# Moving Wo's softmax division from POOL to DVE, with batched new values and paced V gathers

### What is the reference?

```python
q, k, v = (einsum('bsd,ed->bse', x, W) for W in (Wq, Wk, Wv))   # 32 query heads, 8 key/value heads, D = 128
q, k = rope(rmsnorm(q)), rope(rmsnorm(k))
k_all, v_all = concat(cache[block_table], new)                   # 512 cached keys + 32 new ones per sequence
probs = softmax(where(valid, q @ k_all.T * SCALE, -1e30))
o = probs @ v_all                                                # per head
x = x + einsum('bse,de->bsd', o.reshape(B, S, HQ * D), Wo)
```

### What was edited?

In Wo's stage DVE divides each head itself, two heads ahead of the low parts, and POOL divides only head 0. The new columns of both halves of a sequence are transposed together into `pt_ps[0]`, copied by one ACT instruction, and their eight products run together once in eight slots; `o_ps` holds both halves of a sequence in 256 columns of each bank, and DVE copies it out in two parts of two banks. The last sequence keeps the halves apart. The first 16 V gathers on POOL each wait for a V projection unit. The high and low parts of Wo's first head are made before the last slots end.

```diff
-        new_ps = o_ps[:, PER - 1, P:2 * P]
+        new_ps = pt_ps[0][:, 0:HALVES * P]
...
                 for j in range(NCH):
+                        pool.wait_ge(s_square, QK_UNITS + (b * HALVES + f) * NCH + j + 1)
                         gather(b, f, j)
...
-            for n in range(1, HEADS):                 # POOL
-                head(0, n)
-            with pool.Fori(1, HK // 2) as i:
-                for n in range(HEADS):
-                    head(i, n)
...
+                    b, alone = TB * t + (n - 2) // HK, last_of_all(t, n - 2)      # ACT
+                    if n % HK == 1 or n % PER == 1 and alone:
+                        half = slice(f, f + 1) if alone else slice(0, HALVES)
+                        act.wait_ge(s_nt, TP // PER * t + (n - 2) // PER + 1)
+                        if after_start(b):
+                            act.wait_ge(s_pvn, b)
+                        act.activation(new_t[:, half], new_ps.rearrange("p (f n) -> p f n", f=HALVES)[:, half],
+                                       ACT.Copy).then_inc(s_ntc, 1)
...
+                if n == TP - K_AHEAD:
+                    act.activation(wo_hi[:, 0], wo_raw[0][:, 0], ACT.Copy).then_inc(s_wohi, 1)
+                if n == TP:
+                    act.wait_ge(s_o_late, LATE)
+                    act.wait_ge(s_onorm, 2)
+                    act.activation(o_hi[:, 0]..., o_raw[0][:, :, 0:SEQ], ACT.Copy).then_inc(s_ohi, 1)
...
+                if n % HK == 0 and after_start(b):                               # PE, turn_probs
+                    pe.wait_ge(s_ntc, b)
...
-                        new_values((n - 3) % TP // PER, arrived)
+                    elif (n - 3) % HK == HK - 1:
+                        new_values(b, m, arrived, range(HALVES))
...
+            def divide(i, n):                                                    # DVE
+                if g == 0:
+                    dve.wait_ge(s_oin[c], 48 * (i + 1) + (16 if c == 0 else 0))
+                mine = o_raw[c][:, 0:NORMED, cols]
+                dve.tensor_tensor(mine, mine, inv_b[c][:, 0:NORMED, cols], ALU.mult).then_inc(s_onorm, 1)
...
+            divide(0, 1)
+            keep_last(1)
+            divide(0, 2)
+            for n in range(1, HEADS):
                 head(0, n)
+                divide(0, n + 2)
...
+            with dve.Fori(1, HK // 2 - 1) as i:
                 for n in range(HEADS):
                     head(i, n)
+                    divide(i, n + 2)
```

More of the change, by code:

```diff
@@ L352, in build @@
         s_olo = sem("s_olo")
+        s_wohi = sem("s_wohi")
         s_wo = sem("s_wo")
@@ L386, in build, with last_of_all @@
         FETCH_AT = (0, 1, 2, 4, 6, 7, 8, 10)
+        def last_of_all(t, n):
+            return isinstance(t, int) and TB * t + n // HK == NB - 1
         def last_sequence(t, n):
@@ L674, in new_columns @@
                     pool.wait_ge(s_o, k)
-                    pool.wait_ge(s_pvn, k)
+                    pool.wait_ge(s_pvn, TB * t + x // HALVES)
                 if after_start(k - 1):
@@ L742, in _ @@
                     late_group(x)
[L744 to L749, removed]
-            for n in range(1, HEADS):
-                head(0, n)
-            with pool.Fori(1, HK // 2) as i:
-                for n in range(HEADS):
-                    head(i, n)
             pool.wait_ge(s_olo, HQ)
@@ L899, in slot @@
                     act.activation(probs_t[:, n % 2], pt_ps[n % 2][:, :], ACT.Copy).then_inc(s_ptc, 1)
[L900 to L905, removed]
+                    b, alone = TB * t + (n - 2) // HK, last_of_all(t, n - 2)
+                    if n % HK == 1 or n % PER == 1 and alone:
+                        f = (n - 2) // PER % HALVES
+                        half = slice(f, f + 1) if alone else slice(0, HALVES)
[4 more added lines that the diff above has]
+                                       ACT.Copy).then_inc(s_ntc, 1)
                 if do_split:
@@ L926, in _ @@
                 slot(NT - 1, n, n < TP, n < TP - K_AHEAD)
+                if n == TP - K_AHEAD:
+                    act.wait_ge(s_qlo, 2 * NB)
+                    act.wait_ge(s_oin[0], 64)
+                    act.activation(wo_hi[:, 0], wo_raw[0][:, 0], ACT.Copy).then_inc(s_wohi, 1)
+                if n == TP:
+                    act.wait_ge(s_o_late, LATE)
+                    act.wait_ge(s_onorm, 2)
+                    act.activation(o_hi[:, 0].rearrange("d (b s) -> d b s", s=SEQ), o_raw[0][:, :, 0:SEQ], ACT.Copy)\
+                       .then_inc(s_ohi, 1)
             def head(i, n):
                 c, g, h = n // G, n % G, HEADS * i + n
-                if isinstance(h, int) and h == 0:
-                    act.wait_ge(s_o_late, LATE)
                 act.wait_ge(s_onorm, h + 2)
@@ L1073, in turn_probs @@
                     pe.wait_ge(s_ptc, p - 1)
+                b, alone = TB * ((p - n) // TP) + n // HK, last_of_all((p - n) // TP, n)
+                if n % HK == 0 and after_start(b):
+                    pe.wait_ge(s_ntc, b)
+                elif alone and n % PER == 0:
+                    pe.wait_ge(s_ntc, b + 1)
                 for j in range(NCH):
@@ L1077, in turn_probs, with turn_new @@
                 last.then_inc(s_pt, 1)
-            def turn_new(k, n):
+            def turn_new(k, p, f):
                 pe.wait_ge(s_newp, k + 1)
-                if after_start(k):
-                    pe.wait_ge(s_o, k)
-                pe.transpose(new_ps, new_p[:, n % 2].rearrange("p h s -> p (h s)"), ident)\
+                pe.wait_ge(s_ptc, p)
+                pe.transpose(new_ps[:, f * P:(f + 1) * P], new_p[:, f].rearrange("p h s -> p (h s)"), ident)\
                   .then_inc(s_nt, 1)
@@ L1088, in values, with new_values @@
                 f, h = n // PER % UNITS_KEPT, n % PER
+                cols = slice(f % HALVES * P, (f % HALVES + 1) * P)
                 if h == 0:
                     pe.wait_ge(s_v[f], 16 * NCH * arrived)
[L1091 to L1094, removed]
+                if h % 2 == 0 and f % HALVES == 0 and after_start(k):
+                    pe.wait_ge(s_o, k - 1 + h // 2)
+                if h == 0 and isinstance(k, int) and k == GROUPS - 1:
+                    pe.wait_ge(s_o, k)
                 pe.wait_ge(s_ptc, p + 1)
                 for j in range(NCH):
-                    last = pe.matmul(o_ps[:, h, 0:P], vt[:, f, j, h * D:(h + 1) * D],
-                                     probs_t[:, n % 2, j * P:(j + 1) * P], start=(j == 0), stop=False)
+                    last = pe.matmul(o_ps[:, h, cols], vt[:, f, j, h * D:(h + 1) * D],
+                                     probs_t[:, n % 2, j * P:(j + 1) * P], start=(j == 0 and f % HALVES == 0),
+                                     stop=False, skip_group_check=True)
                 last.then_inc(s_pv, 1)
-            def new_values(n, arrived):
-                c, f = n // HALVES % 2, n % HALVES
+            def new_values(b, n, arrived, halves):
+                c = n // HALVES % 2
+                pe.wait_ge(s_ntc, b + 1 + (halves[0] if len(halves) == 1 else 0))
                 if isinstance(arrived, int) and arrived == 1:
@@ L1107, in new_values @@
                     pe.wait_ge(s_vnew[c], 16 * (arrived - 1))
[L1108 to L1111, removed]
+                for f in halves:
+                    for h in range(PER):
+                        q = slice(SEQ * h, SEQ * h + SEQ)
+                        last = pe.matmul(o_ps[:, h, f * P:(f + 1) * P], vn[q, c, f, :], new_t[q, f, :], start=False,
+                                         stop=True, skip_group_check=True)
                 last.then_inc(s_pvn, 1)
@@ L1119, in slot @@
                     turn_probs(p - 2, n - 2)
-                    if (n - 2) % PER == PER - 1:
-                        turn_new(k + (n - 2) // PER, (n - 2) // PER)
+                    m = (n - 2) // PER
+                    if (n - 2) % PER == PER - 1 and last_of_all(t, n - 2):
+                        turn_new(k + m, p - 2, m % HALVES)
+                    elif (n - 2) % HK == HK - 1:
+                        for f in range(HALVES):
+                            turn_new(k + m - 1 + f, p - 2, f)
                 if do_values:
@@ L1124, in slot @@
                     values(p - 3, k + (n - 3) // PER, (n - 3) % TP, arrived)
-                    if (n - 3) % PER == PER - 1:
-                        new_values((n - 3) % TP // PER, arrived)
+                    b, m = TB * t + (n - 3) // HK, (n - 3) % TP // PER
+                    if (n - 3) % PER == PER - 1 and last_of_all(t, n - 3):
+                        new_values(b, m, arrived, (m % HALVES,))
+                    elif (n - 3) % HK == HK - 1:
+                        new_values(b, m, arrived, range(HALVES))
                 if isinstance(t, int) and t == NT - 1 and n == TURN_TOTALS:
@@ L1372, in split_q, with keep_o, keep_last @@
                                   ALU.subtract).then_inc(s_qlo, 1)
[L1374 to L1387, removed]
+            def keep_o(t, n, part):
```

(62 more changed lines are left out.)

### What did one profiled run look like?

One profiled execution on the slowest core, in us unless ns is written; L12 is line 12 of the kernel. 1 busy time (PEld: TensorE's weight loads), 2 busy tenths in 40 slices (PEclk: granted clock), 3 DMA queues, 4 the chain that ended last, 5 costly groups with the idle time before them and its releaser, 6 DMA issues.

```text
span 1217.6 us, 27691 instructions
## 1 busy us (share of the span) xinstructions
PE 1159.4 (95%) x7946; PEld 1009.8 (83%) x7946; DVE 857.2 (70%) x1865; ACT 818.7 (67%) x1835; POOL 727.7 (60%) x715
## 2 busy tenths in 40 slices
PE   2889999999989999999999999999999799999998
PEld 0466778888868999999999999999999777777775
DVE  5667888888714777787778778777778655654464
ACT  1366778888826888888888888888888622222320
POOL 0257678888850566676676676676677835543311
PEclk9899999999989999999999999999999999999999
DMA  8999846655594899989899989989895777877001
GB/s 335 405 403 355 323 148 197 178 179 169 170 321 106 279 314 326 333 293 329 296 332 295 330 288 322 303 289 326 300 314 184 247 244 249 283 221 219 5 1 69
DMA packets 216289, 312.95 MB, mean 257 GB/s; under 512 B 20420, under 2 KB 176836, under 8 KB 207108
## 3 DMA queue, kind: packets, MB, share of 16 engines
q1 hardware_dynamic: 189090, 224.34, 55.5%
q0 software_dynamic: 26240, 86.79, 21.0%
q10 hardware_dynamic: 866, 0.79, 0.2%
HBM read 265.57 MB, written 46.27 MB: 256 GB/s over the span
## 4 chain that ended last, share of the span: by engine, by line
PE 84%; DVE 4%; issue 4%; DMA 3%; SPq 2%; ACT 2%; POOL 1%; DVEq 0%; ACTq 0%; POOLq 0%
PE o_ps L1097 18%; PE proj_ps L997 18%; PE s_ps L1060 16%; PE acc L1151 12%; PE pt_ps L1075 9%; PE turn_ps L1009 3%; DMA w_sb<-w 2%; PE o_ps L1110 2%; PE l_ps L985 2%; PE acc L1190 2%; DVE wo_lo L1444 2%; SPq L448 1%; PE acc L1181 1%; PE acc L1205 1%; PE o_ps L1083 1%
## 5 line engine op out<-in xcount | busy, mean ns | idle before, releaser
L629 POOL DMA_INDIRECT vt<-vcache,v_now x256 | 293.4, 1146 | 69.4 <-issue 67.5
L1097 PE MATMUL o_ps<-probs_t,vt 128*128 128x128 f32 x2048 | 270.7, 275 | 1.4 <-issue 1.3
L1407 DVE CUSTOM_DVE_ANT_0 probs<-s_ps,mask 128x544 f32<-128x544 f32 x256 | 184.0, 719 | 110.3 <-issue 109.0
L1097 PEld LDWEIGHTS o_ps<-probs_t,vt 128*128 128x128 f32 x2048 | 248.9, 192 | 2.0 <-issue 2.0
L899 ACT ACTIVATE probs_t<-pt_ps 128x512 f32<-128x512 f32 x256 | 152.2, 594 | 72.6 <-PE pt_ps L1075 72.0
L917 ACT ACTIVATE probs<-probs,low 128x544 f32<-128x544 f32 x256 | 190.5, 744 | 0.7 <-DVE low L1407 0.7
L1362 DVE TENSOR_TENSOR k_lo<-kt,k_hi 128x544 fp32r<-128x544 f32 x256 | 188.4, 736 | 1.5 <-ACT k_hi L856 1.5
L639 POOL TENSOR_TENSOR straight<-straight,crossed 128x512 f32<-128x512 f32 x80 | 117.7, 1471 | 97.0 <-DVE sumsq L1328 96.6
L1060 PE MATMUL s_ps<-k_hi,q_hi 128*128 128x288 f32 (+1 forms) x512 | 169.3, 331 | 2.7 <-DVE low L1407 2.5
L856 ACT ACTIVATE k_hi<-kt 128x544 fp32r<-128x544 f32 x256 | 167.4, 655 | 0.0
L997 PE MATMUL proj_ps<-w_hi,x1t_hi 128*128 128x512 f32 x384 | 159.7, 416 | 8.1 <-ACT square L887 5.6
(11 more groups left out here) (130 smaller groups left out, 2308.6 us busy)
## 6 DMA issues: line engine op xcount, KB each, us to landing
kt<-kcache SPq DMA_DIRECT2D x512, 128.0 KB
w_sb<-w SPq DMA_DIRECT2D x33, 1024.0 KB, 11.0
w_raw<-wqkv SPq DMA_DIRECT2D x22, 1024.0 KB, 5.6
qk_scratch<-staged SPq DMA_DIRECT2D x80, 256.0 KB, 2.8
q_raw<-qk_scratch SPq DMA_DIRECT2D x32, 512.0 KB, 4.8
o_scratch<-o_sb POOLq DMA_DIRECT2D x30, 512.0 KB
inv_b<-inv_scratch SPq DMA_DIRECT2D x8, 1920.0 KB, 15.6
o_raw<-o_scratch SPq DMA_DIRECT2D x7, 2048.0 KB, 11.6
```

The source lines that it names most:

```text
L629: pool.indirect_dma_start(vt[:, k, j], None, vcache.rearrange("r (f n) -> (r f) n", f=HALVES), bass.IndirectOffsetOnAxis(ap=v_now[:, c, f ...
L1097: last = pe.matmul(o_ps[:, h, 0:P], vt[:, f, j, h * D:(h + 1) * D], probs_t[:, n % 2, j * P:(j + 1) * P], start=(j == 0), stop=False)
L1407: dve.tensor_tensor_reduce(probs[:, n % (2 * PER)], scores_ps, mask[:, n // HK % 2], -SCALE, 3e38, ALU.add, ALU.min, low[:, n % 4:n % 4 + 1])\
```

### What were the times without the change?

| | |
|---|---|
| median of 3 runs | 1216.79 us (1213.91 to 1217.77) |
| profiled execution | 1219.19 us, span 1217.6 us |
| granted clock of TensorE, mean | 0.989 |
| busy PE / DVE / ACT / POOL | 95% / 70% / 67% / 60% |
| PE busy in 420 to 920 us (attention loop) | 500.00 of 500 us |
| PE busy in 330 to 420 us | 82.09 of 90 us |
| PE busy in 970 to 1100 us (Wo) | 120.16 of 130 us |

### Did it help?

The kernel now needs 2.6% less time.

The changed kernel takes 1184.63 us (median of 4 runs, 1183.96 to 1186.08) against 1217.11 before (median of 4 runs; the median of 1216.79 given earlier is of three of them), a ratio of 0.974 (95% interval 0.972 to 0.9759).

What follows compares the result with a forecast made beforehand. PE was taken to bound the kernel at all three places the change acts; 6 us (attention loop) + 5 (V projections' end) + 11 (Wo's stage) = 22 us saved, giving 1195 us, range 1186 to 1206.

Steps and rivals of the forecast that it cites:

- the paced gathers: End of V projections: PE's single 5.6 us wait for ACT, behind a V store, mostly freed, 5 us.
- all three of its terms: Attention loop 6 us, end of the V projections 5 us, Wo's stage 11 us; 22 us in all.
- The low end of its range: Whole kernel: 1186 us, allowing for waits that the prediction counted as PE work.
- the first two terms: Wo's stage, 11 us from waits nearly all gone, and the attention loop, 6 us from one surcharge fewer per sequence.
- what slows DVE in Wo's stage: Wo's stage: DVE slow only while POOL divides; with the division DVE needs 3.1 us a head, below PE's 5.8.
- the size of Wo's waits: Wo's stage: PE waits 10.2 us for DVE's low part, longest 5.4; nearly all should go, 10 us.
- 1 us for the clock: Wo's first head: perhaps 1 us more saved by running at full clock.
- the price of a run of new products: Attention loop: scores after new-value products take 0.94 us against 0.75; paying this once per sequence saves about 6 us.
- surcharge: Attention loop: 0.19 us extra on scores behind new-value products, paid twice a sequence before, once with the batch.
- the early parts of head 0: Start of Wo's stage: making head 0's parts early removes PE's wait there, within the 10 us for Wo's waits.
- Way to slower: Wo's stage: loads that idle POOL 76.6 us delay in-order DVE's low parts; 30 us come back, 1225 us; slower 0.06.
- the feared case: Wo's stage: six load waits ahead of DVE's low parts each outlast its slack by 5 us, giving 1225 us.

### Why the prediction fell short

The main cause of the measured outcome: POOL's division slowed DVE, and DVE's low parts (what is left of `o` and `wo` when the high part is taken off) kept PE waiting in Wo's stage. Taking the division off POOL and preparing the first head early is worth 19.2 us together (1203.79 us with both put back against 1184.63; 17.3 to 17.8 in the traces of Wo's stage), and running the eight products with new values as one batch is worth 10.4 us (1195.05 us with the batch split in two). With the 1.2 us of the paced gathers that is 30.8 of the 32.5 us; the rest is no more than the kernels' runs differ among themselves. The forecast of 22 us had the right stages and in the main the right causes, and mis-sized all three of its terms: Wo's stage gave 17.8 us in the traces for 11, the attention loop 10.6 for 6, the paced gathers at most 3.7 for 5. The low end of its range allowed for waits counted as PE's work; that was the right kind of error, but the first two terms were short by 11 us together and the range allowed 9.

**Right: what slows DVE in Wo's stage.** The prediction held that DVE's low parts are slow only while POOL divides, and that with the division they would take DVE 3.1 us a head. They do: 1.23 + 0.68 + 1.15 us. With POOL made to multiply as much for nothing, DVE again took 2.27 us for the low part of wo and 2.80 for that of o, and the kernel 1190.06 us. In the kernel before, ACT waited for no head divided by POOL, so it was not late heads that PE waited for. The two engines seem to take turns: in a burst of four POOL multiplies in 10.09 us, three DVE instructions of 1.15, 1.23 and 0.68 us took 2.74, 2.80 and 2.27. The Trainium skill, SBUF — State Buffer, section Who interferes with whom, says that a DVE instruction with two SBUF inputs contends with a GpSimd (POOL) instruction that reads SBUF. The trace agrees: both low parts and the division read two tiles from SBUF, and 0.68 us became 2.75.

**Wrong: the size of Wo's waits.** The prediction took the 10.2 us that PE's matmuls wait for the low part of wo as all there is, with 1 us for the clock, 11 in all. The stage held 17.8 us in the two traces (5.6 before its first matmul, 12.2 in its heads), and the runs with both edits put back say 19.2. The failing step is reading that wait row as the loss. Of the 10.2, 5.4 was the start and only some 4.9 lay within the heads; the other 7.3 us of the 12.2 stood in no matmul's wait. Part of it is the clock. These are two heads of the kernel before that follow a wait, with an undisturbed one between them (stretch, its length, busy time of PE, its weight loads, DVE, ACT and POOL, granted clock, DMA share and GB/s):

```profile
974.97:982.29 7.32, 7.32 (x24) 5.86 (x25) 3.10 (x4) 0.00 (x0) 0.00 (x0) 0.75 0.82 321
1000.12:1005.67 5.55, 5.55 (x25) 4.54 (x24) 1.83 (x2) 1.58 (x2) 0.00 (x0) 1.00 1.27 314
1083.98:1091.22 7.24, 7.24 (x25) 5.75 (x25) 5.78 (x2) 0.00 (x0) 5.23 (x2) 0.76 0.13 17
```

PE is busy throughout in all three, yet the first and the third took 1.7 to 1.8 us more: after waits of 5.40 and 1.89 us PE ran part of them at the lower of its two levels (1.2 GHz against 2.4), so that the mean was 0.75 and 0.76. The forecast's 1 us for the clock of the first head was 1.7 (7.32 us against 5.66 after the change), and the second such head was not forecast. The remaining 4 us or so lie mostly in heads of 5.8 to 5.9 and of about 5.66 us, at a granted clock of 1.00, with a short wait or none. There the weight loads waited (10.9 us in 13 waits over the stage); that the modelled ends of the matmuls hid this gap is the likely reading, and no run tests it. Time from one head's first matmul to the next shows it all: 5.54 to 5.55 us for each head after the first now, 5.54 to 7.60 before.

**Wrong: the price of a run of new products.** The prediction counted only the surcharge on the scores behind such a run, 0.19 us a sequence, 6 us in all. The traces show 10.6 us, and the split batch 10.4. That surcharge went as forecast: it is paid once in eight slots now and not twice. Missing was a price that the run itself pays: four products take 0.43 us and eight 0.66, so that a second run costs 0.20 us beside the 0.15 to 0.19 on what follows. PE looked busy through all of it, so no wait row could show it. The Trainium skill, TensorEngine Tiling (Array Packing), section Key Properties, says that a change of tiling mode drains TensorE; these products use 32 rows where all others use 128, and the trace agrees so far that one run more costs about 0.35 us. Whether it is the draining that takes this time, no run here shows.

**Right in kind, too large: the paced gathers.** Forecast as 5 us, they are worth 1.2 us by the runs without the pacing (1185.81 us; the ranges overlap) and up to 3.7 in the traces. PE's wait for ACT falls from 5.6 to 2.8 us only. ACT waits for the stores of V rows as long as before in all, 10.6 us against 10.5; its longest single wait fell from 9.7 to 6.9.

**Right: the early parts of head 0, but not by themselves.** Making the parts of Wo's first head before the last slots end brings 2.3 us once POOL is idle (1186.88 us without it). With POOL dividing it brings 6 to 8 us (1203.79 without it, 1195.6 with; 6.1 in the traces of the two kernels), because then the wait that it removes is 5.5 us long, and the head behind that wait ran at a mean clock of 0.78.

**Way to slower, not taken.** DVE working in order behind the loads of `o_raw` and the inverses was the feared case, at 1225 us. DVE waited for such a load once, for 3.5 us, and the next head of PE still started on time: DVE divides two heads ahead and needs 3.1 of the 5.55 us of a head.

### What carries over to other kernels?

Price a stall by the time from one repeat of a stage to the next, not by the wait rows of the engine that stalls: matmul ends are modelled, weight loads wait beside the matmuls, and the clock can fall behind a wait. Here wait rows of 4.9 us within the heads stood for 12.2. Before giving elementwise work to a second engine, look at what the first does meanwhile: POOL's division made a low part of DVE up to 2.1 us longer, and the same work took DVE itself 1.15 us. Small matmuls of another shape were cheaper in one batch here, although PE looked fully busy either way.

### What did the runs show of the hardware?

- One DVE instruction of two operands (128x512) took 0.68 us beside an idle POOL and 2.27 to 2.75 beside a multiplying one, also when POOL worked on a tile that nobody else touched.
- Four products of 32 rows among matmuls of 128 rows took 0.43 us and eight 0.66; the matmuls or transposes behind a run took 0.15 to 0.2 us more.
- Behind a wait of PE of 1.89 us the mean granted clock was 0.76 over the next 7.24 us, while waits of 1.04 and 1.15 us in the same stage left the next head at 1.00. The length of the wait alone does not decide it: with the early parts of the first head undone, PE waited 1.94 us before Wo and that head still ran at 1.00, in 5.63 us.
